# Four AdaLN/mixture layers on one core: when GpSimd starts its clearings, and where TensorE's first expert products stand around the routing quotients

**Profiler page.** The page is one execution under the profiler, slowest core; times in us unless marked ns, Lnnn a source line. Parts: engine busy times, 40 slices in busy tenths (PEclk is TensorE's granted clock), DMA queues, the critical chain, the costliest instruction groups (busy, mean ns, idle before and its releaser), DMA issues.

```text
span 1192.6 us, 18208 instructions
## 1 busy us (share of the span) xinstructions
PE 1032.1 (87%) x6734; PEld 765.7 (64%) x6760; DVE 765.5 (64%) x1829; ACT 518.0 (43%) x836; POOL 158.1 (13%) x166
## 2 busy tenths in 40 slices
PE   3989999998648899999999953788999999998755
PEld 2878888886436667776766733566666666666432
DVE  4565555554574678888888777536567676676432
ACT  1245445435322554465557312235455536543510
POOL 1120110100307300000000004201212022011000
PEclk9999999999768999999999987999999999999976
DMA  8010000000300221001300003000000000000000
GB/s 319 2 28 15 14 15 14 14 14 2 124 0 1 85 93 54 17 38 53 124 1 1 1 1 107 1 1 1 1 6 1 6 1 5 6 1 6 5 5 5
DMA packets 11800, 35.39 MB, mean 30 GB/s; under 512 B 2570, under 2 KB 5818, under 8 KB 10944
## 3 DMA queue, kind: packets, MB, share of 16 engines
q1 hardware_dynamic: 10464, 33.14, 7.8%
q10 hardware_dynamic: 1152, 1.05, 0.3%
q0 software_dynamic: 96, 0.04, 0.0%
HBM read 33.16 MB, written 1.06 MB: 29 GB/s over the span
## 4 chain that ended last, share of the span: by engine, by line
PE 58%; issue 18%; DVE 15%; DVEq 4%; ACT 2%; POOL 1%; POOLq 1%; another core or an unknown queue 0%; ACTq 0%
PE ps L1118 5%; PE ps L1104 5%; PE ps L836 5%; PE ps L1001 3%; PE ps L1046 3%; PE ps L1258 3%; PE ps L1179 3%; PE ps L1159 2%; DVE arena L1822 2%; PE ps L1197 2%; PE ps L870 2%; PE ps L1021 2%; PE ps L846 2%; PE ps L882 2%; PE ps L994 2%
## 5 line engine op out<-in xcount | busy, mean ns | idle before, releaser
L1926 DVE TENSOR_REDUCE arena<-ps 128x8 f32<-128x2048 f32 x32 | 73.3, 2291 | 37.3 <-PE ps L1159 37.3
L1465 ACT ACTIVATE arena<-ps 128x2048 f32<-128x2048 f32 x32 | 60.1, 1879 | 57.5 <-PE ps L1183 57.5
L1104 PE MATMUL ps<-uR,arena 128*128 128x256 f32 x256 | 74.6, 386 | 0.1
L1258 PE MATMUL ps<-arena 128*128 128x512 f32 x128 | 68.2, 657 | 5.5 <-DVE xacc L2000 4.4
L1021 PE MATMUL ps<-arena,uR 128*128 128x512 f32 x128 | 67.7, 610 | 3.5 <-ACT arena L1411 3.0
L1046 PE MATMUL ps<-arena 128*128 128x128 f32 x512 | 64.9, 281 | 6.7 <-DVE arena L1838 5.0
L1046 PEld LDWEIGHTS ps<-arena 128*128 128x128 f32 x512 | 62.4, 196 | 12.1 <-issue 7.9
L1118 PE MATMUL ps<-arena 128*128 128x256 f32 x256 | 63.9, 395 | 6.6 <-DVE arena L1907 3.7
L1438 ACT ACTIVATE arena<-ps 128x512 f32<-128x512 f32 x64 | 38.0, 598 | 60.5 <-PE ps L1105 54.1
L1118 PEld LDWEIGHTS ps<-arena 128*128 128x128 f32 x256 | 47.9, 194 | 20.0 <-issue 9.6
L836 PE MATMUL ps<-arena 128*128 128x256 f32 x256 | 58.0, 384 | 0.0
(11 more groups left out here) (381 smaller groups left out, 2355.5 us busy)
## 6 DMA issues: line engine op xcount, KB each, us to landing
arena<-in_skills SPq DMA_DIRECT2D x16, 768.0 KB, 5.7
arena<-in_expert_w SPq DMA_DIRECT2D x2, 2048.0 KB, 8.3
arena<-in_l_experts SPq DMA_DIRECT2D x8, 386.5 KB, 3.1
arena<-in_consts_b SPq DMA_DIRECT2D x1, 1152.0 KB, 9.5
x2R<-in_x ACTq DMA_DIRECT2D x8, 128.0 KB, 6.5
arena<-in_L_w SPq DMA_DIRECT2D x2, 512.0 KB, 12.1
arena<-in_phiC SPq DMA_DIRECT2D x1, 1024.0 KB, 12.6
arena<-in_expert_b SPq DMA_DIRECT2D x1, 1024.0 KB, 4.9
```

The costliest lines, as they stand in the source:

```text
L1104: mm(o, phiC[:, st_ * P:(st_ + 1) * P], uR[:, b, :], start=True, stop=False)
L1258: last = mm(low[:, 3, :], pm[:, 2 + j, k * P:(k + 1) * P], w2e[:, j, c * 512:(c + 1) * 512], start=j == 0, stop=j == 1)
L1465: av(pexp[:, t, gp].rearrange("p c h t -> p (c h t)"), scores[:, :, :].rearrange("p c t -> p (c t)"), ACT.Exp, scale=SCALE3).then_inc(s.sc ...
L1926: V.tensor_reduce(nm[:, k, :, 2 * gp:2 * gp + 2], scores[:, :, :].rearrange("p c (h t) -> p c h t", h=2), X, ALU.max, negate=True).then_in ...
```

**Timings so far.**

| What | Value |
|---|---|
| Time, median of 3 (lowest to highest) | 1195.12 us (1194.61 to 1199.27) |
| The profiled execution: its time, its span | 1194.49 us, 1192.6 us |
| Busy share of the span: PE, DVE, ACT, POOL | 87%, 64%, 43%, 13% |
| Mean granted TensorE clock | 0.948 |
| VectorE's last masked scores end (`a_done`) | about 315.4 us |
| Transposes of the quotients begin | 332.25 us |
| Sixteen rounds of maxima | 333.48 to 350.78 us |
| First product with a mask begins | 351.64 us |
| TensorE, experts' first products: three batches (24 matmul records) | 315.55 us, for 7.72 us |
| TensorE, the other five (40 records) | 332.73 us, for 11.05 us |
| TensorE idle: before the transposes, before the first masked product | 8.98 us, 7.85 us |
| Granted clock, 332.2 to 344.0, 344.0 to 351.6, 351.6 to 371.0 and 371.0 to 392.0 us | 0.78, 0.73, 0.59, 0.99 |
| GpSimd clearings, from 315.46 us | 1.80, 0.38 (two), 0.31 and 1.80 us |
| GpSimd product with the mask (L2094), from 321.34 us | 2.37 us |
| GpSimd condition products (L2098), from 326.55 and 328.60 us | 1.91 us each |
| GpSimd then idle until | 362.23 us |

**Computes.**

```python
def _L1_ffn_ref(x, wg, bg, w1, b1, w2, b2, gamma, beta):
    scores = jax.nn.softmax(x @ wg + bg, axis=-1)
    _, top_i = jax.lax.top_k(scores, TOPK)
    mask = jax.nn.one_hot(top_i, E, dtype=scores.dtype).sum(-2)
    masked = scores * mask
    denom = masked.sum(0, keepdims=True) + EPS_GATE      # over the 8 sequences
    route = masked / denom * capacity
    route_e = jnp.transpose(route, (2, 0, 1))
    _, seq_ids = jax.lax.top_k(route_e, S // 2)          # 128 of 256 tokens
    ...
    h = jnp.einsum('ebld,edf->eblf', xg, w1) + b1[:, None, None, :]
    h = jax.nn.gelu(h, approximate=False)
    ...

x = x + _L0_ffn_ref(_L0_cond_ref(x, ...), ...)
x = x + _L1_ffn_ref(_L1_cond_ref(x, ...), ...)
x = x + _L2_ffn_ref(_L2_cond_ref(x, ...), ...)
x = x + _L3_ffn_ref(_L3_cond_ref(x, ...), ...)
```

**Modification.** Two waits move. GpSimd waits for `route_ready` (the quotients are done) in place of `a_done` before it clears its buffers and goes on to the condition products. TensorE puts the transposes of the quotients, and its wait for them, ahead of the third batch of first products in place of the fourth: two batches before, six behind. No instruction that computes is added or removed.

```diff
@@ -922,7 +922,7 @@
             pe.wait_ge(s.consts_bf, 1)
             pe.wait_ge(s.a_done, 1)
             for b in range(NB):
-                if b == 3:
+                if b == 2:
                     pe.wait_ge(s.route_ready, 1)
                     for k in range(K):
                         last = tr(PF[0][:, k * P:(k + 1) * P], route[:, k, :, :].rearrange("p b e -> p (b e)"), ident)
@@ -2062,7 +2062,7 @@
 
             walk(ORDER_A["POOL"], step_a)
 
-            pool.wait_ge(s.a_done, 1)
+            pool.wait_ge(s.route_ready, 1)
             G.memset(phib3, 0.0)
             for c in range(2):
                 G.memset(nmd3[c], 0.0)
```

**After the run.** New time over old: 0.9963, so close to no change.

The changed kernel took 1190.49 us (median of 8, 1187.96 to 1192.32) against 1194.76 us before (median of 8, 1193.86 to 1199.27). The ratio is 0.9963, 95% interval 0.9948 to 0.9978: the medians are 4.3 us apart, clear of noise, where 8.1 us had been forecast. The profiled executions stand closer, 1194.49 and 1191.77 us, 2.7 us apart; what follows is read from these two.

The account below looks back on a forecast made before the run. The prediction took VectorE to bound the middle stretch, with TensorE idle 7.85 us for the masks. Removing VectorE's waiting beside GpSimd gave 1195.1 - 8.1 = 1187.0 us, range 1183.5 to 1190.0 us.

Parts of the forecast that it names:

- what GpSimd cost VectorE: Middle stretch, 315.4 to 351.64 us: five VectorE operations wait beside GpSimd; removing that waiting wins about 8.1 us, all on the path.
- the maxima run freely beside GpSimd: Middle stretch: about 12 us of GpSimd's work moves beside the maxima, taken to run as freely as L1728 (0.58 us).
- The strongest way to the other side: Maxima and replacements held like two-input products lose about 10 us; with lower clock about 1198 us; slower by over 0.5%: 0.03.
- the split of the batches: Transposes start near 324 us; two batches of first products end near 320.7 us, the other six near 338, before masks at 343.
- the part behind hangs on the masks and moves forward whole: Everything after the masks was to start earlier by the full middle gain of 8.1 us.
- a possible bonus: Behind the masks: TensorE's shorter gaps may lift its clock of 0.59, or leave it; not counted in the sum.

**Why the forecast gain of 8.1 us became 4.3 us.**

**The main cause.** The gain in the middle stretch, from the first reduction of the quotients to the first product with a mask, was there in full: 36.15 us down to 28.06 us. In the profiled executions the changed kernel was then 8.9 us ahead, and 6.2 us of that were lost 340 us later, in the third layer's mixture step and just behind it, because TensorE's clock stood at half rate (1.2 GHz in place of 2.4) over products that had run at full rate before: in three pieces of the same work the granted clock was 0.54, 0.75 and 0.82, where it had been 1.00, 0.80 and 1.00. With the waits there filled by spare products of constants, the granted clock was 1.00 over the products in question in both kernels, the changed kernel kept its lead of 9.1 us through that part, and it took 1182.46 us against 1194.37 us for the kernel before with the same products. The spare products were worth 0.7 us to the kernel before (1195.05 us without them in those comparisons) and about 8 us to the changed one (1190.49 us without, from a comparison of another time). In that part alone they were worth 1.1 and 7.4 us by the traces. So the kernel before happened to lose little there.

The sum in the profiled executions is 0.7 us late at the start, 8.1 us won, 1.5 us won behind the masks and 6.2 us lost, 2.7 us in all. The medians are 4.3 us apart, so the other executions lost less on the whole; only one of the changed kernel was traced, and by the same sum without the late start their loss is about 5.3 us, an estimate.

**Right: what GpSimd cost VectorE.** The forecast read stretched VectorE instructions as waits for GpSimd and priced them by the same instruction unstretched: three operations on two buffers of 256 columns of 2.94, 2.17 and 1.98 us against 0.43 us, a copy of 1.59 us and a 32-column operation of 1.15 us. They came to 0.42, 0.42, 0.43, 0.29 and 0.18 us. The sum of 8.1 us measured 8.09 us. The Trainium skill, "SBUF — State Buffer", section "SBUF: two separate sides", has this as an exclusive lock on a port pair that VectorE and GpSimd share, taken for a whole instruction; the trace of the kernel before agrees, as the operation of 2.94 us (L1747) ended 0.3 us behind GpSimd's product of 2.37 us and the two others as closely behind products of 1.91 us. That GpSimd came first is shown for those two alone; the first one's record begins 0.28 us ahead of GpSimd's.

**Right, on thin ground: the maxima run freely beside GpSimd.** The strongest way to the other side was that the maxima and replacements would be held as two-input products are. They took 428 to 430 ns and 408 to 411 ns, while GpSimd's clearings ran on to 328.98 us and then its products for 6.2 us. The forecast rested this on one operation with one input, the reduction of 0.58 us beside a clearing. But the copy and the 32-column operation have one buffer as input too, and they were held by clearings in the same trace; and none of the rows on which it stood had a one-input operation beside one of GpSimd's products. So these rows did not settle it, and there was some luck in this step.

**Right in time, but not needed: the split of the batches.** TensorE was free for the transposes with two batches ahead. It was so with three: with GpSimd's wait changed alone the three batches ended 0.92 us ahead of the transposes, these began 8.67 us after the first reduction (8.68 us with both edits), and the kernel took 1189.41 us. The forecast said that three batches ended at 323.3 us and the quotients at about 324, and did not draw the conclusion.

**Wrong: "the part behind hangs on the masks and moves forward whole".** This step failed. No wait was found that had stayed behind: with the clock up, the lead was 9.12 us at 400 us and 9.11 to 9.19 us from 700 to 741 us. It did not move whole in TensorE's speed: 6.2 us were lost there. The forecast's sum put the clock at nothing and named it only just behind the masks, as a possible bonus; that bonus came (1.5 us by 380 us), and the far larger effect lay where no edit of the change reaches. The view of the clock by slices showed 8 and 7 tenths from 686 to 745 us in the kernel before, so part of that work ran at half rate already; it was a place to ask what would happen to it when moved by 8 us. The same groups took 2.02 or 3.07 us, 2.05 or 3.78 us and 7.17 or 8.85 us in different kernels, and a group of 32 products at 197.89 us, ahead of every edit, took 3.81 us in the kernel before and 5.44 us in the changed kernel with a delay of some 3 us put in behind it. The Trainium skill, "TensorE: Matmul & The Clock Gate", Part 1, calls the slow stretch at a kernel's start run-variable: the same kernel showed 6, 11 or 14 slow products. The traces agree in so far as the same instructions ran slow in one execution and not in another, here some 200 us behind the start.

**The range was too narrow** for this: 1183.5 to 1190.0 us held the middle gain with a small error, not a stretch of 70 us whose length can vary by 6 us. Eight runs of the changed kernel alone spread over 4.4 us. The four of it with TensorE kept busy spread over 1.3 us, but ten of the kernel before with the same products over 4.0 us, so no narrower spread is shown.

**What stays open.** Which rule sets the half-rate stretches was not measured. The runs show that they fell on other work with the work 9 to 10 us early (6.2 us lost, one profiled execution of each of two kernels) and with it 8 us early (2.1 us lost, one profiled execution), and that filling the waits removed them from the groups that had cost time. That the position in time decides, and not chance from one execution to the next, is not shown: no kernel was traced twice. Behind 1100 us the profiles moved against each other by up to 3.6 us more, which was not followed.

**What to carry to other kernels.**

Where VectorE and GpSimd run side by side, compare each VectorE instruction with its own shortest length: here the excess was GpSimd's, and it goes away if GpSimd's long operations are laid beside instructions that are not held (here maxima and replacements; one input is not the mark, as a copy with one was held by a clearing). A gain far ahead of a stretch in which TensorE has many short waits can be lost there to the clock, with every wait unchanged; so widen the range by what those products would cost at half rate, and when a gain comes out small, compare product lengths group by group before looking for a new wait. Filling TensorE's waits with spare products tests for this. In the changed kernel it was worth more than the change itself, about 8 us against 4.3 us; in the kernel before, 0.7 us.

**What the runs showed of the hardware that was not expected.**

The clock fell without any long idle time of TensorE ahead of it. The changed kernel's slow products began near 682.7 us, ahead of the part in which 6.2 us were lost. In the 9.5 us up to 683.5 us TensorE was busy 6.84 us, and no wait was longer than 0.69 us:

```profile
674.00:683.50 9.50, 6.84 (x30) 3.35 (x29) 8.63 (x17) 2.49 (x6) 0.00 (x0) 0.96 0.00 0
```

Over the same work in the kernel before, with the same waits, it was busy 6.65 us of 9.5, and the granted clock stayed at 1.00:

```profile
682.90:692.40 9.50, 6.65 (x31) 3.36 (x30) 8.63 (x17) 2.63 (x6) 0.00 (x0) 1.00 0.00 0
```

Also, a product of two buffers of 256 columns (L1739) took 0.43 us beside one of GpSimd's clearings in the kernel before, while the copy right behind it took 1.59 us for 0.29, until the clearing ended. Operations of the same shape on two buffers were held by GpSimd's products. So not every VectorE operation that GpSimd's products hold is held by its clearings. The Trainium skill, "SBUF — State Buffer", section "SBUF: two separate sides", has two-input operations contend only with a GpSimd operation that reads SBUF. This one case agrees, as a clearing reads nothing.

```profile
317.80 0.43 DVE L1739 TENSOR_TENSOR arena<-msk,arena 128x256 f32<-128x256 f32 x1
```
